# Attention with a per-batch MLP: six-term bf16 output product, moved front jobs, and row maxima packed into units of 1024 columns

**Profile.** The page is one execution under the profiler, slowest core; times in us unless marked ns, Lnnn a source line. Parts: engine busy times, 40 slices in busy tenths (PEclk is TensorE's granted clock), DMA queues, the critical chain, the costliest instruction groups (busy, mean ns, idle before and its releaser), DMA issues.

```text
span 2169.0 us, 81434 instructions
## 1 busy us (share of the span) xinstructions
PE 2105.2 (97%) x35837; PEld 1351.1 (62%) x35837; DVE 1631.1 (75%) x3245; ACT 1578.1 (73%) x3122; POOL 482.8 (22%) x1073
## 2 busy tenths in 40 slices
PE   5999999999889999999999999999999999999997
PEld 4888888888554455565555556555555655555553
DVE  6335243442667999999999999999999999999940
ACT  4445354442137788888888889888898988889897
POOL 3111110110011122131322313132231312313142
PEclk9999999999999999999999999999999999999999
DMA  7434484323143112122222212222222222221010
GB/s 208 149 125 137 133 166 155 110 79 105 34 72 69 39 37 47 39 45 57 52 54 52 64 38 67 53 52 53 52 64 43 62 55 50 53 52 44 24 61 21
DMA packets 99938, 155.87 MB, mean 72 GB/s; under 512 B 13176, under 2 KB 79936, under 8 KB 99584
## 3 DMA queue, kind: packets, MB, share of 16 engines
q1 hardware_dynamic: 98768, 149.88, 26.7%
q10 hardware_dynamic: 816, 0.79, 0.1%
HBM read 98.78 MB, written 51.71 MB: 69 GB/s over the span
## 4 chain that ended last, share of the span: by engine, by line
PE 66%; ACT 3%; issue 1%; POOL 0%; DVE 0%; POOLq 0%
PE sc L1219 22%; PE pv L1247 21%; PE ring L316 20%; ACT pr L1158 3%; PE sc L1266 2%; PE sc L1284 1%; PE sc L1256 0%; ACT zt L1165 0%; PE sc L1275 0%; DVE ring L329 0%; DVE mx L327 0%; POOL yo L1132 0%; POOL pr L1092 0%; POOLq L1010 0%; POOL wo L1134 0%
## 5 line engine op out<-in xcount | busy, mean ns | idle before, releaser
L1158 ACT ACTIVATE pr<-sc 128x512 f32<-128x512 f32 (+3 forms) x2560 | 1259.6, 536 | 183.9 <-PE sc L1219 142.4
L329 DVE CUSTOM_DVE_ANT_0 ring<-ring,mask 128x640 f32<-128x640 f32 (+2 forms) x976 | 866.3, 911 | 86.3 <-PE ring L316 71.7
L1219 PE MATMUL sc<-qs,ks 99*32 99x512 bf16 (+3 forms) x10240 | 875.5, 350 | 11.4 <-issue 7.1
L316 PE MATMUL ring<-ks,qs 96*32 96x512 bf16 (+3 forms) x10576 | 718.1, 337 | 6.1 <-POOL zs L1140 3.9
L1247 PE MATMUL pv<-pr,vq 128*17 128x256 f32 (+1 forms) x9216 | 684.5, 367 | 0.7 <-POOL pr L1092 0.4
L327 DVE TENSOR_REDUCE mx<-ring 128x1 f32<-128x768 f32 (+3 forms) x496 | 476.3, 960 | 25.6 <-PE ring L316 16.8
L1219 PEld LDWEIGHTS sc<-qs,ks 99*32 99x32 bf16 x10240 | 295.3, 95 | 270.7 <-ACT pr L1158 52.6
L316 PEld LDWEIGHTS ring<-ks,qs 96*32 96x32 bf16 x10576 | 294.3, 97 | 215.7 <-DVE mx L329 25.7
L1092 POOL TENSOR_SCALAR_AFFINE_SELECT pr<-pr 128x256 f32<-128x256 f32 x512 | 205.9, 406 | 893.8 <-ACT pr L1158 892.7
L1247 PEld LDWEIGHTS pv<-pr,vq 128*17 128x17 f32 x9216 | 265.6, 98 | 136.5 <-issue 3.2
L681 ACT ACTIVATE g<-psH,b1c 128x512 f32<-128x512 f32 x128 | 88.1, 689 | 245.0 <-PE psH L720 245.0
(11 more groups left out here) (95 smaller groups left out, 1404.9 us busy)
## 6 DMA issues: line engine op xcount, KB each, us to landing
qk_scr<-parts SPq DMA_DIRECT2D x64, 384.0 KB, 3.1
qs<-qk_scr SPq DMA_DIRECT2D x96, 256.0 KB, 4.1
ks<-qk_scr SPq DMA_DIRECT2D x96, 256.0 KB, 4.0
v_scr<-vp SPq DMA_DIRECT2D x64, 136.0 KB, 2.7
vq<-v_scr SPq DMA_DIRECT2D x16, 544.0 KB, 3.7
x_in<-in_x SPq DMA_DIRECT2D x16, 512.0 KB, 7.2
y<-in_x SPq DMA_DIRECT2D x16, 512.0 KB, 4.7
y_scr<-y SPq DMA_DIRECT2D x16, 512.0 KB, 3.0
```

The costliest lines, as they stand in the source:

```text
L316: ins = pe.matmul(pair[r:r + COLS, at + k1:at + k1 + w], q[0:KROWS, h, t * P + r:t * P + r + COLS], k[0:KROWS, h, k0 + k1:k0 + k1 + w], st ...
L329: ins = nc.vector.tensor_tensor_reduce(out=piece, in0=piece, in1=mask[:, MW - keys:MW], scale=1.0, scalar=NEG, op0=ALU.add, op1=ALU.max, a ...
L1158: nc.scalar.activation(pr[h // 2][probs(n, s)][:, h % 2, q0:], sc[i % 3][:, q0:], ACT.Exp).then_inc(sc_done, 1)
L1219: ins = pe.matmul(to[r:r + COLS, q0:], k[:, h, j * P + r:j * P + r + COLS], q[:, h, c * CH + q0:(c + 1) * CH], start=True, stop=True)
```

**Starting point.**

| what | value |
|---|---|
| time, median of 3 runs | 2170.49 us (2169.52 to 2171.24) |
| the profiled execution: its time, its span | 2170.77 us, 2169.0 us |
| TensorE busy | 2105.2 us, 97% |
| VectorE busy | 1631.1 us, 75% |
| ScalarE busy | 1578.1 us, 73% |
| GpSimd busy | 482.8 us, 22% |
| chain that ended last: TensorE | 66% |
| TensorE's wait for the cleared head sums at the start of attention (L316 on L1140) | 3.9 us, once |

**Computes.**

```python
xn = layernorm(x)
Q, K, V = (heads(xn @ W + b) for W, b in ((WQ, bQ), (WK, bK), (WV, bV)))
A = softmax(where(causal, Q @ K.T / sqrt(16), -1e5))
attn = einsum('bhsd,de->bse', A @ V, WO) + 16 * bO
h = gelu(xn @ W1.T + scale * (xn @ m1[b].T) + b1)
ffn = h @ W2.T + scale * (h @ m2[b].T) + b2
out = x + attn + ffn
```

**Patch.** Three things change together.

- Output: GpSimd splits the summed heads and `WO` into three bf16 parts each. Six pairs of parts are laid under one another as 108 contraction rows, so `sum` transposes bf16 and `out` is a bf16 product of 108 rows, where it was fp32. `sum_in_parts` is a new GpSimd job in the order, and the copy of the transposed sums is 108 x 512 where it was 128 x 128.
- Front: the transposition of the next chunk comes after the projections (before: in their middle), its copies and split after the chunk's own outputs, and statistics, root, inverse and norm at other places of the slot. An Exp closes ScalarE's list of the front, and TensorE's waits for the cleared tiles at the start of attention are moved or gone.
- Maxima: a row's keys are cut at 1024 columns, where they were cut in halves, and the pieces are packed side by side into units of up to 1024 columns, largest first. `row_maxima` is gone. `LEAD` is 10 (before 12), `SCORES_AHEAD` 0.3 (0.2), `MAXIMA_PULL` 0.02 (0.01), and `Forecast` has the new job times.

```diff
+OUT_TERMS = [(0, 0), (0, 1), (0, 2), (1, 0), (1, 1), (2, 0)]
+ROWS = DH + 2
+OUT_ROWS = len(OUT_TERMS) * ROWS
+ALIKE = [sum(a == part for a, _ in OUT_TERMS) for part in range(PARTS)]
...
 CUT = TT * (CB - 1)
 SETS = [(0, CUT), (CUT, KT)]
 
 
+def full_units(t0, t1):
+
+    pieces = [(h, t, k0, min(MW, (t + 1) * P - k0), slot)
+              for t in range(t0, t1) for h in range(GH) for slot, k0 in enumerate(range(0, (t + 1) * P, MW))]
+    units = []
+    for piece in sorted(pieces, key=lambda piece: -piece[3]):
+        for unit in units:
+            used = sum(other[3] for other in unit)
+            if used + piece[3] <= MW:
+                unit.append(piece + (used,))
+                break
+        else:
+            units.append([piece + (0,)])
+    return units
+
+
+NA = len(full_units(*SETS[0]))
+MAXIMA = full_units(*SETS[0]) + full_units(*SETS[1])
+NM = len(MAXIMA)
+
+
 def maximum_at(h, t):
 
     t0, t1 = SETS[t >= CUT]
     return GH * t0 + (t1 - t0) * h + t - t0
 
...
+LEAD = 10
 PASSES = 4
...
+    def parts(self, m):
+        self.order.append(("parts", m))
+        self.pool = max(self.pool, self.pe) + 2.0
+        self.rest.append((("sum", m), self.pool))
...
 def maxima_products(pe, pair, q, k, unit):
 
     for h, t, k0, keys, _, at in MAXIMA[unit]:
-        for k1 in range(0, keys, CH):
-            w = min(CH, keys - k1)
+
+        cuts = [0] + [k1 for k1 in range(1, keys) if (at + k1) % CH == 0] + [keys]
+        for k1, k2 in zip(cuts, cuts[1:]):
+            w = k2 - k1
             for r in range(0, P, COLS):
                 ins = pe.matmul(pair[r:r + COLS, at + k1:at + k1 + w], q[0:KROWS, h, t * P + r:t * P + r + COLS],
                                 k[0:KROWS, h, k0 + k1:k0 + k1 + w], start=True, stop=True)
...
-UNITS_IN = [[2] * HT + [4] * TT, [2] * HT + [NA - 48, 0, 0, 0]]
+UNITS_IN = [[1] * HT + [4] * TT, [2, 1] * (HT // 2) + [NA - 36, 0, 0, 0]]
...
                         nc.gpsimd.tensor_scalar(parts[:, k, 0], qk32[:, k], 1.0, 0.0, ALU.mult, ALU.add).then_inc(hi_ready, 1)
+                        if k == 0 and 2 <= m + 1 < NCH:
+                            norm(m + 1)
 
                 norm(0)
+                norm(1)
                 for i in SLOTS_ALL:
-                    if i + 1 < NCH:
-                        norm(i + 1)
...
-                        if k == 2 and m + 1 < NCH:
-                            high_turned(m + 1)
-                        if k == 4 and m + 1 < NCH:
-                            turned(m + 1)
+                        if k == 2 and m == 0:
+                            high_turned(1)
+                        if k == 4 and m == 0:
+                            turned(1)
...
+                        if k == 0 and 2 <= m + 1 < NCH:
+                            root(m + 1)
...
+                        if k == 1 and m + LAG < NCH:
+                            turned(m + LAG)
...
-                    if i + 2 < NCH:
-                        root(i + 2)
+                    if 2 <= i + 1 < NCH:
+                        high_turned(i + 1)
                     if 0 <= i + 1 - LAG < NCH:
                         table(ACT.Gelu)
+
+                table(ACT.Exp)
...
-                        if k == 2 and m + 1 < NCH:
-                            turn(m + 1)
+                        if k == 2 and m == 0:
+                            turn(1)
...
+                    if 2 <= m + 1 < NCH:
+                        turn(m + 1)
...
-                        if k == 2 and m + 1 < NCH:
-                            low_turned(m + 1)
+                        if k == 2 and m == 0:
+                            low_turned(1)
+                        if k == 3 and m + 2 < NCH:
+                            statistics(m + 2)
                         if k < 4:
                             dve.wait_ge(hi_ready, 4 * m + k + 1)
                             if m >= 1:
                                 dve.wait_ge(low_ready, 4 * m - 3 + k)
 
                             nc.vector.tensor_tensor(qk32[:, k], qk32[:, k], parts[:, k, 0], ALU.subtract).then_inc(rest_ready, 1)
+                        if k == 0 and 2 <= m + 1 < NCH:
+                            inverse(m + 1)
                         if k > 0:
                             dve.wait_ge(mid_ready, 4 * m + k)
                             nc.vector.tensor_tensor(parts[:, k - 1, 2], qk32[:, k - 1], parts[:, k - 1, 1], ALU.subtract).then_inc(low_ready, 1)
...
                 for i in SLOTS_ALL:
                     if i < NCH:
                         split(i)
+                    if 2 <= i + 1 < NCH:
+                        low_turned(i + 1)
                     if i < NCH and i % CB == 0:
                         own_hidden(i // CB)
-                    if i + 2 < NCH:
-                        statistics(i + 2)
-                        inverse(i + 2)
                     if 0 <= i - LAG:
                         finish(i - LAG)
                     if i < NCH and i % CB == 1:
...
+                def place_wo():
+
+                    sp.wait_ge(wo_step, 4)
+                    for i, (_, part) in enumerate(OUT_TERMS):
+                        sp.dma_start(wo[ROWS * i:ROWS * (i + 1)], wp[:, part]).then_inc(wo_placed, 16)
...
+                def sum_in_parts(m):
+
+                    b, c = divmod(m, CB)
+                    z = zs[b % 2][:, TT * c:TT * (c + 1), 0:ROWS]
+                    ends = [ROWS * sum(ALIKE[:part]) for part in range(PARTS + 1)]
+                    block = lambda part: zp[:, :, ends[part]:ends[part + 1]].rearrange("p t (a n) -> p t a n", n=ROWS)
+                    pool.wait_ge(z_added, CB * (QB * b + QB - 1) + c + 1)
+                    if m >= 1:
+                        pool.wait_ge(sc_ready, SC["sum", m - 1] + 1)
+                    nc.gpsimd.tensor_scalar(block(0), z.unsqueeze(2).broadcast_to([P, TT, ALIKE[0], ROWS]), 1.0, 0.0, ALU.mult, ALU.add).then_inc(p_step, 1)
+                    pool.wait_ge(p_step, 4 * m + 1)
+                    nc.gpsimd.tensor_tensor(zl[:], z, zp[:, :, 0:ROWS], ALU.subtract).then_inc(p_step, 1)
+                    pool.wait_ge(p_step, 4 * m + 2)
+                    nc.gpsimd.tensor_scalar(block(1), zl[:].unsqueeze(2).broadcast_to([P, TT, ALIKE[1], ROWS]), 1.0, 0.0, ALU.mult, ALU.add).then_inc(p_step, 1)
+                    pool.wait_ge(p_step, 4 * m + 3)
+                    nc.gpsimd.tensor_tensor(zp[:, :, ends[2]:ends[3]], zl[:], zp[:, :, ends[1]:ends[1] + ROWS], ALU.subtract).then_inc(p_step, 1)
...
                     nc.gpsimd.tensor_tensor(y[m % 4][:, rows], fs[half][:], y[m % 4][:, rows], ALU.add).then_inc(y_added, 1)
 
-                nc.gpsimd.memset(wo[:], 0.0).then_inc(wo_cleared, 1)
+                nc.gpsimd.tensor_scalar(identb[:], ident[:], 1.0, 0.0, ALU.mult, ALU.add).then_inc(ident_cast, 1)
                 for v in range(2):
                     nc.gpsimd.memset(zs[v][:], 0.0).then_inc(zs_cleared, 1)
                 pool.wait_ge(zs_cleared, 2)
                 for v in range(2):
                     nc.gpsimd.memset(zs[v][:, :, DH:DH + 1], float(H)).then_inc(zs_set, 1)
                     nc.gpsimd.memset(zs[v][:, :, DH + 1:DH + 2], 1.0).then_inc(zs_set, 1)
...
                     act.wait_ge(sc_ready, i + 1)
-                    nc.scalar.activation(zT[:], sc[i % 3][:, 0:P], ACT.Copy).then_inc(sc_done, 1)
...
+                    if n == 0 and s == 0 and piece == 0:
+                        pe.wait_ge(pv_cleared, 1)
                     if s == FIRST[c] and piece == 0:
...
                 def turn_sum(m):
-                    b, c = divmod(m, CB)
+                    if m == 0:
+                        pe.wait_ge(ident_cast, 1)
                     to = score_bank(("sum", m))
-                    pe.wait_ge(z_added, CB * (QB * b + QB - 1) + c + 1)
+                    pe.wait_ge(p_step, 4 * (m + 1))
                     for t in range(TT):
-                        ins = pe.matmul(to[COLS * t:COLS * (t + 1), 0:P], zs[b % 2][:, TT * c + t], ident[:], start=True, stop=True)
+                        for r in range(0, OUT_ROWS, COLS):
+                            r1 = min(r + COLS, OUT_ROWS)
+                            ins = pe.matmul(to[r:r1, t * P:(t + 1) * P], zp[:, t, r:r1], identb[:], start=True, stop=True)
                     ins.then_inc(sc_ready, 1)
 
                 def heads_out(m, half):
                     to = score_bank(("out", m, half))
                     pe.wait_ge(sc_done, SC["sum", m] + 1)
-                    pe.wait_ge(wo_loaded, 16 * 3 * TT)
+                    pe.wait_ge(wo_placed, 16 * len(OUT_TERMS))
                     for t in range(2):
                         for r in range(0, P, COLS):
-                            ins = pe.matmul(to[r:r + COLS, D * t:D * (t + 1)], zT[:, r:r + COLS], wo[:, 2 * half + t], start=True, stop=True)
+                            at = (2 * half + t) * P + r
```

(66 more changed lines are left out.)

**Outcome.** The kernel now needs 1.1% less time.

The changed kernel took 2145.57 us (2143.75 to 2148.91, 4 runs) where the kernel before took 2170.86 us in the same runs: a ratio of 0.9886, with a 95% interval of 0.9869 to 0.9903, or 25.3 us less. The profiled execution of after has a span of 2146.8 us. TensorE is busy for 2085.0 us, VectorE for 1618.2, ScalarE for 1532.8 and GpSimd for 506.0.

A forecast was written before the change was run, and what follows sets the result against it. TensorE was taken to bound the kernel. The sum: 2170.5 - 15.6 (output) - 2 (drain) - 3.9 (start wait) - 3 (maxima) - 2 (front) + 2 (last chunk) = 2146 us, range 2130 to 2158 us.

The forecast's parts named there:

- the largest term: Output product in the saturated attention stretch: bf16 for fp32 saves 1.3 us on each of twelve chunks, 15.6 us.
- one bf16 pass costs about a quarter: Output product: 1.73 us per chunk in fp32 become an estimated 0.43 us in bf16.
- 15.6 us forecast for twelve chunks in the saturated stretch: Output product where TensorE is saturated: 1.3 us saved on each of twelve of the 16 chunks.
- The drain: Last four chunks, paced by ScalarE: perhaps 2 us gained; splits and wider copy before the last output: 2 us back.
- TensorE's 3.9 us wait for the cleared sums goes as well: Start of attention: TensorE's wait for the cleared sums disappears, saving 3.9 us.
- products fall from 172 to 162 per group, mainly narrow ones; I estimate 3 us: Maxima in attention: fewer products, narrow 128-column records costing 218 ns, far from a quarter of 381; 3 us saved.
- The reordered front: Front: TensorE is already full, so reordering wins only at its start and end, 2 us.
- VectorE's total: Row maxima: columns and 96 pieces per group of heads are kept, so VectorE's total stays.
- The way to end slower: Attention: short pieces hold ring banks, splits delay masks; TensorE idles about 2 us per group, ending near 2178 us.

**Why the prediction came out right.**

The predicted time, 2146 us, was met within half a microsecond. The mechanism of the largest term was right, but to meet the total so closely was luck: two other terms were wrong, in opposite directions. A group here is one batch's four heads; sixteen follow one another, and 94.36 us is the time of one in the middle of attention.

**The main cause: fewer TensorE columns in the output product.** The step "one bf16 pass costs about a quarter" of the fp32 product was right. In the middle of attention one half of a chunk's product, fp32 before, held TensorE for 0.86 us; after, both bf16 halves together hold it for 0.44:

```profile
1420.66 1.05 PE L1284 MATMUL sc<-wo,zT 128*32 128x256 f32 x16
1421.52 0.62 PE L316 MATMUL ring<-ks,qs 96*32 96x512 bf16 x8
```

```profile
1413.68 0.61 PE L1358 MATMUL sc<-wo,zT 108*32 108x256 bf16 x16
1414.12 0.61 PE L1317 MATMUL pv<-pr,vq 128*17 128x256 f32 x8
```

Put into the kernel alone, the bf16 output cut the time from 2170.23 to 2154.9 us, 15.3 of the 25.3. And with the bf16 product made four times over in the changed kernel, so that TensorE got those columns back and all the rest stayed, the time rose from 2145.57 to 2165.15 us. Counted from the list of jobs, with four passes for fp32 and one column per cycle of 2.4 GHz (the timeline further down shows 512 columns in 0.22 us), a middle group has 91.20 us of TensorE work before and 89.92 after, 1.28 less; the group's time fell from 94.36 to 93.09 us, 1.27 less. That the two agree so closely in the full change is partly chance: the output alone took off 1.14 per group and the maxima's part alone 0.24. So the 15.6 us forecast for twelve chunks in the saturated stretch were nearer to 13.7 with the output alone.

The Trainium skill, page "FP8 and Floating Point Precision", section "TensorE Precision Notes", says that true fp32 takes four passes through the array. The trace agrees: before, the 8 fp32 products of 256 columns of one half, four side by side, held TensorE for 0.86 us, which at the granted clock of 1.00, the level of 2.4 GHz, is four times their 512 columns.

**The drain: the gain right, the loss too large.** Forecast were 2 us of gain where ScalarE paces the last chunks and 2 us of loss from the GpSimd splits at the very end. With the output alone the last group became 3.2 us shorter, 2.1 more than a middle one did. The tail, from ScalarE's last copy of finished values to the end, became 0.5 us longer than in the profile before, 14.5 us for 14.0: the four splits took 1.59 us, and the shorter products behind them gave most of it back. But four kernels that keep the fp32 output (the front alone, the maxima's part alone and its two halves) have tails of 14.5 us too. The clock differs there: the granted clock was 0.65 around the last fp32 product before (2160 to 2164 us), and 0.50 in the kernel with the maxima's part alone (2149 to 2153 us). So the loss was between nothing and 0.5 us, not 2.

**The step that failed, first: "TensorE's 3.9 us wait for the cleared sums goes as well".** Only 2.3 us of the wait went, and their time came back some microseconds later. Before, TensorE starts attention at 629.43 us, after a wait of 3.85, and then stops once for 7.08 us, waiting for nothing that the profile shows. In the changed kernel it starts at 625.87 us, still after a wait of 1.55 us that the profile puts down to its own sequencer, and stops twice, for 3.91 and 6.28 us. The timeline of TensorE before:

```profile
629.43 0.51 PE L316 MATMUL ring<-ks,qs 96*32 96x512 bf16 x8 [3.85 <-POOL zs L1140]
...
654.64 0.51 PE L1219 MATMUL sc<-qs,ks 99*32 99x384 bf16 x4 [7.08 <-issue]
```

and after:

```profile
625.87 0.61 PE L327 MATMUL ring<-ks,qs 96*32 96x512 bf16 x8 [1.55 <-PEq L488]
...
644.84 0.55 PE L1336 MATMUL sc<-ident,zt 128*32 128x68 f32 x10 [3.91 <-issue]
...
658.98 0.62 PE L1287 MATMUL sc<-qs,ks 99*32 99x256 bf16 x8 [6.28 <-issue]
```

The first stop falls in the middle of one job of 32 records that has no wait of its own between them. With the output alone, where this wait is also gone, it is much the same: start at 626.94 after the same 1.55, stops of 0.61, 2.66 and 5.99 us, 2.2 us more than before in sum, and the first group ends at 737.22 us, for 737.15 before. So the 3.9 us of the sum were worth about nothing. This rests on one profile of each kernel; the end of the first group varies by 3.5 us between the profiles of the eight kernels.

**The step that failed, second: "products fall from 172 to 162 per group, mainly narrow ones; I estimate 3 us".** A unit is what one tensor of the ring takes, up to 1024 columns of scores in PSUM of which VectorE reads the row maxima; the ring has two. The reason was wrong. A narrow product costs only its columns, as the timeline of TensorE before shows: 16 records of 128 columns, four side by side, keep it for 0.22 us, until the next job starts, and so do 4 records of 512.

```profile
1425.49 0.42 PE L316 MATMUL ring<-ks,qs 96*32 96x128 bf16 x16
1425.71 0.41 PE L1219 MATMUL sc<-qs,ks 99*32 99x512 bf16 x4
1425.93 0.63 PE L1247 MATMUL pv<-pr,vq 128*17 128x256 f32 x8
```

Of the 218 ns of a 128-column record about 160 overlap with its neighbours', since four such records one behind another take 0.22 us together; a record's length against another's says nothing about what a shape costs where the engine is full. The packing alone, with 10 fewer products and 15 fewer units per group, left the middle group at 94.43 us, for 94.36 before.

And the term was too small: the maxima's whole part, put in alone, gave 9.1 us, not 3. The prediction said nothing of the three constants of the order (when scores and maxima get precedence, and how many units the second set leads), and gave them no price. The packing alone gave 2.6 us (interval of the ratio 0.9981 to 0.9999). The constants alone made the kernel 33 us slower, 2203.33 us. Together they gave 9.1: the constants are worth 6.4 us on packed units and cost 33 on the old ones. The old units are 79% full on average, 810 of 1024 columns, and the packed ones 96%, 981 columns. With the old units and the new constants TensorE's loads waited 23.4 us in 400 for VectorE to empty a ring tensor, and a middle group took 97.0 us; with packed units that wait was 6.6 us and the group took 94.1. So the packing's use is that it lets the new order in. That a ring of two less full units holds less work ahead is how I explain it; no run varied the ring or one constant alone, so the cause of the 33 us is argued and not shown.

What the new order gives on packed units is 0.3 us per middle group and 2.1 us in the last one (84.01 for 86.09 with packing alone). Why the middle groups gain, with the same columns, stays open.

**The reordered front.** Forecast were 2 us; put in alone, the medians differ by 2.6, but the interval of the ratio (0.9984 to 1.0003) doesn't tell it from nothing.

**VectorE's total, right.** It was said not to change, since columns and pieces stay. It was busy for 1631.1 us before and 1618.2 after, 0.8% less.

**The way to end slower** was that units of many short pieces hold the ring longer, and that the splits delay the diagonal masks, at some 2 us per group together. Neither came: in 400 us of attention TensorE's loads waited 4.7 us for the ring in the changed kernel, for 7.1 before, and from 700 to 2100 us its products and loads waited at most 1 us in all for the masked tiles in either kernel.

Summed up: of the 24.5 us forecast, 19.5 belong to the output with the start and the tail, which gave 15.3 alone; 3 to the maxima, which gave 9.1; and 2 to the front, whose medians differ by 2.6. That is 4.2 too much against 6.1 and 0.6 too little. The three alone add up to 27.0 us and the whole change gave 25.3, so 1.7 us are lost where they meet; with that, the errors cancel.

**What to carry to other kernels.**

Where an engine is full for whole stages, take the period of a repeated stage from one marker instruction and compare it with the engine's columns: a saving of 1.28 us of columns in a group of 94 showed there as 1.14 and 1.27 us, and what lies at the two ends shows apart. Price a shape by how far apart its jobs start, not by the length of one record. Constants of a list order belong to the layout that they were found with; test them with the old layout too, since here they were worth 6 us on one and cost 33 on the other. And a forecast that lands within half a microsecond should still be taken apart term by term: here four of its terms were off.

**What the hardware showed that I had not expected.**

At the start of attention all engines stand still for some microseconds, waiting for nothing that the profile shows, while the DMA engines are full with the rows of the second group. The stretch of that stop in the kernel before and the one behind it, busy time by engine, then clock and DMA share:

```profile
647.50:654.50 7.00, 0.07 (x4) 0.00 (x0) 0.67 (x2) 0.17 (x1) 0.10 (x1) 0.73 1.04 132
654.50:658.00 3.50, 3.36 (x36) 1.41 (x40) 1.09 (x1) 1.09 (x2) 0.41 (x1) 0.50 0.96 128
```

The granted clock fell in the stop and stood at 0.50, the level of 1.2 GHz, in the 3.5 us after it. In every run the stops in this region, the wait at the start included, came to between 10.2 and 12.3 us, wherever the start lay. TensorE stops for more than 1 us without a wait that the profile shows only here, twelve times in the eight kernels, and each time it goes on 1.5 to 1.9 us after a 16.4 KB packet of the instruction queue q8 has landed: before, the packet lands at 653.02 us and TensorE goes on at 654.64; after, at 643.18 and 657.10 us, and TensorE goes on at 644.84 and 658.98. So the stops are waits for instructions, as far as traces can show it. My reading is that these come late behind the row loads: from 630 to 656 us the instruction queue moved 2 packets of 0.03 MB in all, beside 3.53 MB of other loads that held the 16 engines for 103.8% of the time. No run took those loads away, so this last step is argued and not shown.

The Trainium skill, page "Advanced Engine Details and Errata", section "Sequencer and Instruction Queues" (ISA Cache), says that a sequencer keeps instructions in cache lines of 16 KB, 256 instructions each. The trace agrees with the size: 281 packets of the instruction queue moved 4.60 MB before, 16.4 KB each. By this count they hold 71,936 instructions, where the trace has 71,674 products and weight loads of TensorE, so the queue is most likely TensorE's own. What a late line costs that section doesn't say.
